# Four stages of a two-layer decoder: first attention with rows normalised a turn ahead, merged attention with plain gathers and another order at its beginning

**Profile.** The page is one execution under the profiler, slowest core; times in us unless marked ns, Lnnn a source line. Parts: engine busy times, 40 slices in busy tenths (PEclk is TensorE's granted clock), DMA queues, the critical chain, the costliest instruction groups (busy, mean ns, idle before and its releaser), DMA issues. The chain is left out here.

```text
span 2824.6 us, 39898 instructions
## 1 busy us (share of the span) xinstructions
PE 2320.4 (82%) x12094; PEld 1614.6 (57%) x12095; DVE 1255.8 (44%) x2632; ACT 837.7 (30%) x1879; POOL 887.2 (31%) x1110
## 2 busy tenths in 40 slices
PE   6788775445489993568888889799999999999998
PEld 3444563123267772223333333365569999999998
DVE  4444225541234443557767777358712222222222
ACT  2221210110044441246556566421212122122121
POOL 1000000046600006474444411022225545545544
PEclk9999765777799996689999999999999999999999
DMA  9200110072245556454434311230017777777775
GB/s 339 75 0 0 34 41 16 0 259 98 96 144 156 157 157 108 101 106 99 101 81 90 85 57 57 78 105 30 16 39 252 236 246 253 235 248 252 235 248 178
DMA packets 203553, 360.74 MB, mean 128 GB/s; under 512 B 29302, under 2 KB 182367, under 8 KB 195272
## 3 DMA queue, kind: packets, MB, share of 16 engines
q1 hardware_dynamic: 160456, 299.94, 31.0%
q0 software_dynamic: 43008, 59.70, 10.9%
HBM read 261.83 MB, written 97.13 MB: 127 GB/s over the span
## 5 line engine op out<-in xcount | busy, mean ns | idle before, releaser
L2469 PE MATMUL me_hp<-me_xgT,me_w 128*128 128x160 f32 x3072 | 440.3, 300 | 0.6 <-DVE me_xgT L2511 0.6
L2469 PEld LDWEIGHTS me_hp<-me_xgT,me_w 128*128 128x128 f32 x3072 | 424.6, 191 | 1.5 <-DVE me_xgT L2511 0.7
L1288 DVE TENSOR_REDUCE hd_nmax<-hd_wide 128x2 f32<-128x1024 f32 x256 | 307.8, 1219 | 120.9 <-PE hd_wide L1040 116.7
L1222 ACT ACTIVATE hd_prob<-hd_slim 128x512 f32<-128x512 f32 x512 | 276.5, 600 | 204.9 <-PE hd_slim L1051 202.8
L2525 DVE TENSOR_TENSOR me_hid<-me_act_out,me_hp 128x160 f32<-128x160 f32 x384 | 123.4, 321 | 371.8 <-ACT me_act_out L2497 348.8
L2478 PE MATMUL me_op<-me_hid,me_w 128*128 128x160 f32 x1536 | 235.9, 303 | 0.0
L1051 PE MATMUL hd_slim<-hd_q_stack,hd_k_stack 100*128 100x512 bf16 x512 | 200.8, 395 | 32.7 <-ACT hd_prob L1222 24.7
L1040 PE MATMUL hd_wide<-hd_k_stack,hd_q_stack 97*128 97x512 bf16 x512 | 203.3, 402 | 26.5 <-DVE hd_rest L1283 14.9
L2497 ACT ACTIVATE me_act_out<-me_hp 128x160 f32<-128x160 f32 x384 | 116.9, 304 | 345.7 <-PE me_hp L2469 345.7
L2478 PEld LDWEIGHTS me_op<-me_hid,me_w 128*128 128x128 f32 x1536 | 213.7, 190 | 2.6
L937 POOL DMA_INDIRECT all_x<-outputs,rt_place x128 | 201.0, 1570 | 42.2 <-issue 36.3
(11 more groups left out here) (374 smaller groups left out, 3661.1 us busy)
## 6 DMA issues: line engine op xcount, KB each, us to landing
me_w<-in_L_ffn_w_exp SPq DMA_DIRECT2D x64, 2304.0 KB
places<-z_zero SPq DMA_DIRECT2D x23, 1008.0 KB, 10.9
mr_e_xt<-places SPq DMA_DIRECT2D x160, 144.0 KB, 2.2
outputs<-mr_e_y SPq DMA_DIRECT2D x160, 128.0 KB, 1.7
part_rows<-hd_parts SPq DMA_DIRECT2D x48, 256.0 KB
hd_k_stack<-part_rows SPq DMA_DIRECT2D x192, 64.0 KB
hd_q_stack<-part_rows SPq DMA_DIRECT2D x192, 64.0 KB
mr_w<-in_L_ffn_w_in SPq DMA_DIRECT2D x4, 2048.0 KB
```

What stands on the lines that cost most here:

```text
L1222: nc.scalar.activation(prob[:, u, :], slim[:, slim_slot(bt, item), :], ACT.Exp, scale=D ** -0.5)\
L1288: nc.vector.tensor_reduce(nmax[:, g % 2, n // 2, c:c + 2], wide[:, at], AX.X, ALU.max, negate=True)\
L2469: last = nc.tensor.matmul(hp[:, f % 3, half * CAP:(half + 1) * CAP], w1[:, sl, c, cols], xgT[:, sl, c, :], start=(c == 0), stop=(c == DC - 1))
```

**Old kernel.**

| | us |
|---|---|
| median of three runs | 2802.77 |
| the profiled execution | 2826.41 |
| its span, first to last instruction | 2824.6 |
| TensorE (PE) busy | 2320.4 |
| VectorE (DVE) busy | 1255.8 |
| ScalarE (ACT) busy | 837.7 |
| GpSimd (POOL) busy | 887.2 |

**Task.**

```python
def _L0_attn_ref(x, weight_qkv, out_w, out_b):     # on layernorm(x), added to x
    qkv = mix_precision_matmul(x, weight_qkv)      # column bands in fp16 and fp32
    q, k, v = jnp.split(qkv, 3, axis=-1)
    q = q / jnp.sqrt(jnp.asarray(d, dtype=q.dtype))
    s = jax.nn.softmax(jnp.einsum('bqd,bkd->bqk', q, k), axis=-1)
    return jnp.matmul(jnp.einsum('bqk,bkd->bqd', s, v), out_w.T) + out_b

# _L0_ffn_ref: each row is sent to TOP_K = 4 experts
y = y.at[tok].add(out)

def step(h, x_t):                                  # _L1_attn_ref, on layernorm(x)
    h = h * A + x_t                                # then a product with BC, added to x
    return (h, h)

# _L1_xattn_ref: softmax attention of 16 heads of 16 columns, queries from
# layernorm(x), keys and values from ctx_1024, then a product with Wo, plus bo
```

**Change tried.** In the first attention the statistics of a turn's rows (`sums`) are taken at the end of the turn two before, and their means, roots and the normalised rows (`normed`) are made behind the row maxima of the turn before. ScalarE takes the root behind its exponentials.

In the merged stage the expert rows of batches 0 and 1 are gathered plainly into parts of `prob`, and VectorE adds them (`add_rows`). Loads have semaphores of their own (`loaded`, `mask_loaded`, `rec_loaded`, `out_loaded`), and engines wait for them where they use what they load. Three memsets move from GpSimd to VectorE. Stacks are loaded in another order, for keys ahead of queries; part 0 and the rest are made in two halves; the third part of batch 0's keys comes behind the gathers of batch 1; statistics of batch 1 and the rows of the maxima move between the first energies. In the loop the additions of the bias, the gathers and the statistics of the batch three ahead move by some places.

```diff
-        nc, half_diff, var, dev = self.nc, self.half_diff, self.var, self.dev
+        self.spread(dve, nth)
+        self.root(dve, nth)
+    def spread(self, dve, nth):
+        nc, half_diff, var = self.nc, self.half_diff, self.var
         ts = bass.ds(nth * self.tiles, self.tiles)
...
         nc.vector.tensor_scalar(var[:], var[:], EPS, None, ALU.add).then_inc(self.var_ready, 1)
+    def root(self, dve, nth):
         dve.wait_ge(self.dev_ready, nth + 1)
         dve.sem_inc(self.passed, 1)
-        chain.link(nc.vector.reciprocal(self.rstd[:, ts], dev[:]))
+        chain = Chain(dve, self.chained)
+        chain.turn(nth * self.LINKS + self.LINKS - 1)
+        chain.link(self.nc.vector.reciprocal(self.rstd[:, bass.ds(nth * self.tiles, self.tiles)], self.dev[:]))
...
                             nc.scalar.activation(dst, turned[:, half, :], ACT.Copy).then_inc(turned_free, 1)
-                    if more:
-                        norm.scalar(act, i + 1)
                     for sl in range(2):
...
                                                  accum_out=total[:, sl, qc:qc + 1]).then_inc(score_free, 1)
+                    if more:
+                        norm.scalar(act, i + 1)
                     for sl in range(2):
...
             def _(dve):
-                def norms(n):
+                def sums(n):
...
                         nc.vector.bn_stats(stats[:, t, :], x[:, t, :]).then_inc(first_stats, 1)
+                def normed(n):
                     dve.wait_ge(first_stats, n * PER_TURN + PER_TURN)
-                    norm.vector(dve, n)
-                dve.sem_inc(proj_free, 2)
-                dve.sem_inc(out_free, 2)
-                norms(0)
-                dve.wait_ge(loaded, 80)
-                nc.vector.tensor_copy(w_low[:], w_low32[:]).then_inc(w_ready, 1)
-                def turn(i, more):
+                    norm.spread(dve, n)
+                    norm.root(dve, n)
                     for sl in range(2):
-                        b = i * 2 + sl
-                        dve.wait_ge(batch_done, b + 1)
+                        b = n * 2 + sl
                         for j in range(TB):
...
                             last.then_inc(xn_ready, 1)
+                dve.sem_inc(proj_free, 2)
+                dve.sem_inc(out_free, 2)
+                sums(0)
+                normed(0)
+                dve.wait_ge(loaded, 80)
+                nc.vector.tensor_copy(w_low[:], w_low32[:]).then_inc(w_ready, 1)
+                sums(1)
+                def turn(i, more, still_more):
                     for sl in range(2):
...
                                     .then_inc(proj_free, 1)
-                    if more:
-                        norms(i + 1)
                     for sl in range(2):
...
                                 .then_inc(nmax_ready, 1)
+                    if more:
+                        dve.wait_ge(turned_full, i * NTURN + 4)
+                        normed(i + 1)
                     for sl in range(2):
...
                             nc.vector.bn_stats(stats[:, b * TB + j, :], x[:, b * TB + j, :]).then_inc(stats_done, 1)
-                with dve.Fori(0, TURNS - 1) as i:
-                    turn(i, True)
-                turn(TURNS - 1, False)
+                    if still_more:
+                        sums(i + 2)
+                with dve.Fori(0, TURNS - 2) as i:
+                    turn(i, True, True)
+                turn(TURNS - 2, True, False)
+                turn(TURNS - 1, False, False)
                 dve.wait_ge(stats_done, NT)
...
         NORM_AT, ADDED_AT = ((1, 0), (1, 2)), ((2, 0), (2, 5))
-        SUMS_AT, CHAIN_AT, ROOT_AT = ((3, 3), (3, 4)), ((3, 5), (3, 6)), (3, 6)
+        SUMS_AT, CHAIN_AT, ROOT_AT = ((3, 4), (3, 5)), ((3, 5), (3, 6)), (3, 6)
         THIRD_AT = (0, 6)
...
             + [("energy", 0, n // NSTEP, n % NSTEP) for n in range(NSTEP + LEAD)]
+        def row(r, j, n):
+            at = (1 - r) * NUNIT // 2 + j * TOP // 2 + n // 2
+            return prob[:, at, (n % 2) * D:(n % 2 + 1) * D]
...
-                def stacks(b, g):
+                def part_stored(b, a, part):
+                    if part == 0:
+                        sp.wait_ge(part0_ready, (b * 2 + a) * DC + DC)
+                    else:
+                        sp.wait_ge((part1_ready, part2_ready)[part - 1], b * 2 + a + 1)
+                    store_part(a, part)
+                def stacks(b, g, a, copies):
                     rows = slice(g * GH * DH, (g + 1) * GH * DH)
-                    for a, (stack, which) in enumerate(((k_stack, K_PARTS), (q_stack, Q_PARTS))):
-                        for n, part in enumerate(which):
-                            sp.dma_start(stack[n * DH:(n + 1) * DH, b % 2, g * GH:(g + 1) * GH, :],
-                                         part_rows[a, part, rows, :].rearrange("(h e) s -> e h s", e=DH)).then_inc(stacked[g], 16)
+                    stack, which = ((k_stack, K_PARTS), (q_stack, Q_PARTS))[a]
+                    for n in copies:
+                        sp.dma_start(stack[n * DH:(n + 1) * DH, b % 2, g * GH:(g + 1) * GH, :],
+                                     part_rows[a, which[n], rows, :].rearrange("(h e) s -> e h s", e=DH)).then_inc(stacked[g], 16)
                 load_ctx(0)
-                sp.dma_start(wbc[:], w_bc.rearrange("(c p) n -> p c n", p=P)).then_inc(loaded, 16)
-                sp.dma_start(decay[:], decay_in.rearrange("(c p) -> p c", p=P), allow_slow_non_contiguous=True).then_inc(loaded, 16)
+                for dst, src in ((wk, w_kT), (wq, w_qT), (wv, w_vT)):
+                    sp.dma_start(dst[:], src[:, :]).then_inc(loaded, 16)
+                sp.dma_start(mask, mask_in.rearrange("b x y s -> (b x y) s")).then_inc(mask_loaded, 16)
+                sp.dma_start(wbc[:], w_bc.rearrange("(c p) n -> p c n", p=P)).then_inc(rec_loaded, 16)
+                sp.dma_start(decay[:], decay_in.rearrange("(c p) -> p c", p=P), allow_slow_non_contiguous=True).then_inc(rec_loaded, 16)
+                sp.dma_start(bias[:], b_o.rearrange("(a n) -> a n", a=1).to_broadcast([P, D])).then_inc(out_loaded, 16)
+                sp.dma_start(wo[:], w_oT.rearrange("(c p) n -> p c n", p=P)).then_inc(out_loaded, 16)
...
                     mask_row(b)
-                    for a in range(2):
-                        sp.wait_ge(part0_ready, b * 2 + a + 1)
-                        store_part(a, 0)
-                        sp.wait_ge(part1_ready, b * 2 + a + 1)
-                        store_part(a, 1)
-                        sp.wait_ge(part2_ready, b * 2 + a + 1)
-                        store_part(a, 2)
-                    sp.wait_ge(stored, (b + 1) * 6 * 16)
-                    for g in range(NG):
-                        stacks(b, g)
+                    for part in range(3):
+                        part_stored(b, 0, part)
+                    sp.wait_ge(stored, b * 96 + 48)
+                    for g in range(2):
+                        stacks(b, g, 0, range(NPAIR))
+                    for part in range(2):
+                        part_stored(b, 1, part)
+                    sp.wait_ge(stored, b * 96 + 80)
+                    stacks(b, 0, 1, range(NPAIR - 1))
+                    part_stored(b, 1, 2)
+                    stacks(b, 1, 1, range(NPAIR - 1))
+                    sp.wait_ge(stored, b * 96 + 96)
+                    for g in range(2):
+                        stacks(b, g, 1, range(NPAIR - 1, NPAIR))
+                    for g in range(2, NG):
+                        for a in range(2):
+                            stacks(b, g, a, range(NPAIR))
                 earlier.clear(sp)
...
                                         pattern=[[DH, P // DH], [0, DH]], channel_multiplier=-1).then_inc(blocks_ready, 1)
-                for n, (t, value) in enumerate(((ones_bf, 1.0), (nparts[:], 0.0), (zero[:], 0.0))):
-                    if n:
-                        pool.wait_ge(zeroed, n)
-                    nc.gpsimd.memset(t, value).then_inc(zeroed, 1)
-                pool.wait_ge(zeroed, 3)
                 def gathers(r, first, last):
...
                                                      compute_op=ALU.add).then_inc(gathered[j], 16)
+                def gathered_rows(r, tiles):
+                    for j in tiles:
+                        wait(pool, gathered[j], r * TOP * 16)
+                        for n in range(TOP):
+                            nc.gpsimd.indirect_dma_start(out=row(r, j, n), out_offset=None, in_=outputs[:, :],
+                                                         in_offset=bass.IndirectOffsetOnAxis(ap=place[:, r * TB + j, n:n + 1], axis=0))\
+                                .then_inc(gathered[j], 16)
...
                 ALL = TB * TOP
-                gathers(0, 0, ALL)
-                pool.wait_ge(loaded, 8 * 16)
+                gathered_rows(0, range(TB))
+                pool.wait_ge(zeroed, 3)
+                pool.wait_ge(ones_loaded, 32)
+                pool.wait_ge(mask_stored, 16)
```

(62 more changed lines are left out.)

**Estimate beforehand.** TensorE was taken to set the pace in the first attention, with GpSimd's gathers waiting for each other at the merged one's beginning. 29 + 6 + 3 = 38 us; 2803 - 38 = 2765 us, 8 times in 10 between 2745 and 2787.

**Outcome.** The kernel now needs 1.2% less time.

The changed kernel takes 2770.01 us (median of four runs, 2767.05 to 2770.6), the kernel before 2800.48 us (four runs beside it, 2797.4 to 2808.96). The ratio is 0.9884, with a 95% interval from 0.986 to 0.9908: faster by about 30 us, 1.2%.

What follows compares the result with a forecast made beforehand.

Steps and rivals of the forecast that it cites:

- 29 from the first attention: First attention: net gain of 29 us from removed waits and faster matmuls, less work given back in mid turn.
- Two waits of TensorE for VectorE leave the first attention: First attention: waits for normalised rows (14.1 us) and of the scores (12.3 us) go, 26 us gained.
- Faster matmuls without these waits: First attention: matmuls and transposes run faster once the waits are gone, an estimated 8 us gained.
- 5 us given back in mid turn: First attention, mid turn: normalising before VectorE's copies and the root before ScalarE's probability copies cost 5 us over three turns.
- 6 us at the beginning of the merged stage: Merged stage's beginning: plain gathers save 5.5 us, additions give back 3, earlier maxima rows hide most of 3.93; 6 us gained.
- 3 us gained in the loop: Merged stage's loop: the split residue and the spread gathers gain 3 us.
- The strongest way to the other side: Mid-turn normalising holds up products, later keys' third part delays the merged attention's stacks; about 2808 us, no separate chance given.

**Why the prediction was right, and where it was not.**

The prediction said 2765 us, 38 us less than before, with 29 from the first attention, 6 from the beginning of the merged stage and 3 from its loop. Measured were 2770 us and 30 us less. The direction and the two places that gain were right. That the total lies so near is in part luck: the three terms measured about 22, 18 and a loss of 6 to 10 us, so an error of 12 us one way met errors of 7 and of 9 to 13 us the other way.

The measured gain has two causes. In the first attention VectorE's statistics and normalising no longer stand in TensorE's way: with only that stage changed the kernel took 2777.97 us against 2799.1, 21 us less. In the merged stage the expert rows of two batches are gathered plainly: its loop begins 18.4 us sooner, and with gathers that add, all else as changed, 16.6 us of this were gone and the kernel took 2780.27 us, 10 us more than the changed one. The merged stage's change alone gave 9 to 11 us (2788.12 against 2799.1), since up to 10 us of its gain are lost again in the loop by the new place of the bias.

- *Two waits of TensorE for VectorE leave the first attention, 26 us.* Right, 24 us. TensorE waited 14.1 us at three turn beginnings for normalised rows and 12.3 us for scores behind statistics; in the changed kernel it waits 2.4 us there and not at all for the scores.
- *Faster matmuls without these waits, 8 us.* Right in kind and too small, 14 us. The three turn beginnings took 7.4 us less from their first transpose on, without the wait, and the scores another 6.7 us less than their waits account for. The granted clock from 90 to 110 us rose from 0.74 to 1.00 of full speed.
- *5 us given back in mid turn.* Right in kind and too small, 11 us. ScalarE takes the root ahead of its first probability copies, so that TensorE waits 2.73 us where it waited 1.21, in each of three turns: 4.6 us more. The transposes behind that take 1.97 and not 1.14 us each time, another 2.5, and the products behind them 4.2 more in all. The products can't be put to the longer wait alone: the last turn had 8.8 us for them in both kernels, with a wait of 1.21.
- *The start of the first attention was left out of the sum.* VectorE casts the low weights only behind 6.19 us of normalising, and TensorE waits for the cast until 22.6 us, before until 18.2. With the cast back in front the first attention ended 6.3 us sooner, in one run (295.2 against 301.5 us). It cost about 5 us. The four parts, 24 and 14 won, 11 and 5 lost, make up the 21.6 us of the profiles, where 29 were forecast.
- *6 us at the beginning of the merged stage.* The term that was most mis-sized: 18.4 us by the profiles. The prediction counted only the waits of gathers for each other (5.5 us) and took the gather itself for unchanged. But GpSimd is busy with a plain one for 0.95 us and with an adding one for 1.55. Over the 16 gathers of batch 0 this is 9.6 us, of the 15.2 us by which the batch's last tile comes sooner. With adding gathers and all else as changed, the loop began 105.7 us after the stage's start against 89.1 with plain ones and 107.5 before; so 16.6 of 18.4 us are the gathers, their waits for each other included, and everything else that moved there has at most 2 us.
- *3 us gained in the loop.* Wrong in sign. The loop and the end of the stage took 632.7 us against 626.9 before (623.2 in another profile of the same old loop). GpSimd's bias additions moved from the second group of heads to the last and now run for 2.8 us beside VectorE's small steps for mean and variance, of which three stretch from 0.17 to about 0.65 us; ScalarE's root, its exponentials and TensorE wait behind them. With the bias alone put back the steps took 0.17 us, the stretch 622.7 us and the kernel 2757.43 us, 10 to 13 us less than with the whole change. The other moves in the loop are then worth little together, 0.5 to 4 us: in the batch that was measured group by group 2.9 us won in the last group, 2.3 lost in the first. Which of them wins and which loses no run shows.
- *The strongest way to the other side, 2808 us, with the stacks of the merged stage held up.* It didn't come: the products of the first attention were held up by less than the waits had cost, and the first energy of the stage was computed 70.7 us after its start, before 86.4, although the keys' third part is made later.

**What to carry to other kernels.**

Price an indirect gather with an addition and a plain one separately, by what each holds its issuing engine for, before you count the waits between them: where a queue of gathers sets the start of a stage, that difference comes once per gather, up to the point from which another engine sets the pace. Before you move work of GpSimd to a quiet place, look at what VectorE does at that moment; a chain of small dependent steps there can be stretched several times over, and engines behind it wait for each of them. When work is pulled ahead of a loop, follow the very first iteration on its own: what the first matmul waits for can be a small step that now stands behind a large one. And price a gap by the one that was there before at the same place: here 1.21 of the 2.73 us were old.

**What the runs showed that was not expected.**

- GpSimd was busy for 0.95 us per plain gather of 128 rows of 256 fp32 values and for 1.55 us per one that adds, each with 0.30 us behind it; these medians were the same within 0.01 us in every run that has them.
- Steps of VectorE over 128x8 fp32 elements, of 0.17 us, took 0.63 to 0.67 us beside GpSimd's additions of 128x256 elements, the step with one tensor input (0.67) as much as those with two. The kernel before shows it too, with 128x4 elements, at a place ahead of its loop where the two met (0.61 to 0.64 us).
- The scattering of rows to the experts took 203.7 us in one profiled execution of the kernel before and 177.2 to 178.4 us in the six other profiles, that of the changed kernel among them, in code that is the same in all. In the long one GpSimd waited four times for VectorE's rows, 40.3 us in all; in the changed kernel's once, 15.9 us. What caused the further waits is open; it means that stages of two profiles have to be compared one by one with the timed runs beside them.
